# A fused decoder layer on eight cores: cross-attention biases added during copies out of PSUM, and the block mask product split in four

**Profile.** The page is one execution under the profiler, slowest core; times in us unless marked ns, Lnnn a source line. Parts: engine busy times, 40 slices in busy tenths (PEclk is TensorE's granted clock), DMA queues, the critical chain, the costliest instruction groups (busy, mean ns, idle before and its releaser), DMA issues.

```text
span 108.1 us, 2295 instructions; the slowest of 8 cores (105.2 to 108.1 us)
## 1 busy us (share of the span) xinstructions
PE 98.3 (91%) x884; PEld 72.7 (67%) x884; DVE 59.5 (55%) x149; ACT 55.6 (51%) x92; POOL 31.6 (29%) x75
## 2 busy tenths in 40 slices
PE   5769999999999899799999999999999999999900
PEld 2134656665686568575775689976999799999700
DVE  3913288976789858858679354403671445115130
ACT  4011446963875999957842566662198122211602
POOL 6999003027004404204333040400400048001340
PEclk9999999999999999999999999999999999999999
DMA  2999999100016576434100000000000000000211
GB/s 55 157 302 282 316 339 353 42 0 0 3 20 101 79 273 226 64 53 68 35 0 6 3 0 0 6 0 0 0 6 0 0 0 0 6 0 0 78 67 49
DMA packets 7474, 8.08 MB, mean 75 GB/s; under 512 B 2852, under 2 KB 6438, under 8 KB 7464
## 3 DMA queue, kind: packets, MB, share of 16 engines
q1 hardware_dynamic: 7464, 7.94, 27.1%
HBM read 6.33 MB, written 1.08 MB: 69 GB/s over the span
## 4 chain that ended last, share of the span: by engine, by line
PE 85%; DMA 5%; DVE 3%; ACT 2%; POOL 1%; issue 1%; SPq 0%; POOLq 0%
PE ps L795 41%; PE ps L1031 10%; PE ps L810 9%; DMA wqkv<-in_w_qkv 5%; PE ps L811 4%; PE ps L970 4%; PE ps L830 3%; PE ps L871 2%; PE ps L989 2%; PE ps L847 2%; PE ps L880 2%; PE ps L978 2%; PE ps L964 1%; PE ps L909 1%; PE ps L1001 1%; PE ps L886 1%
## 5 line engine op out<-in xcount | busy, mean ns | idle before, releaser
L507 POOL TENSOR_SCALAR ve<-mv 128x1 f32<-128x1 f32 x12 | 2.7, 228 | 49.7 <-DVE mv L673 49.5
L718 DVE SCALAR_TENSOR_TENSOR hf<-ps,silu 128x256 f32<-128x256 f32 x12 | 5.1, 423 | 19.5 <-ACT silu L404 19.5
L795 PE MATMUL ps<-x2f,wgate 128*128 128x128 f32 x96 | 13.0, 278 | 0.0
L404 ACT ACTIVATE silu<-ps 128x256 f32<-128x256 f32 x12 | 4.6, 383 | 15.8 <-PE ps L795 15.7
L795 PE MATMUL ps<-x2f,wup 128*128 128x128 f32 x96 | 12.7, 275 | 0.0
L795 PEld LDWEIGHTS ps<-x2f,wgate 128*128 128x128 f32 x96 | 12.0, 192 | 1.0 <-issue 0.4
L810 PE MATMUL ps<-wqkv,x_in 128*128 128x512 f32 x16 | 10.6, 748 | 1.6 <-DMA wqkv<-in_w_qkv 1.6
L795 PEld LDWEIGHTS ps<-x2f,wup 128*128 128x128 f32 x96 | 11.7, 192 | 0.0
L1031 PE MATMUL ps<-wdown,hf 128*128 128x256 f32 x48 | 11.6, 382 | 0.0
L500 POOL TENSOR_TENSOR q_stack<-qk_n,q_stack 128x512 f16<-128x512 f32 x4 | 4.8, 1203 | 20.5 <-ACT q_stack L294 20.5
L1031 PEld LDWEIGHTS ps<-wdown,hf 128*128 128x128 f32 x48 | 8.6, 190 | 1.0
(11 more groups left out here) (108 smaller groups left out, 188.9 us busy)
## 6 DMA issues: line engine op xcount, KB each, us to landing
wqkv<-in_w_qkv SPq DMA_DIRECT2D x2, 384.0 KB, 5.3
wgate<-in_w_gate SPq DMA_DIRECT2D x1, 768.0 KB, 8.0
wup<-in_w_up SPq DMA_DIRECT2D x1, 768.0 KB, 9.2
wdown<-in_w_down SPq DMA_DIRECT2D x1, 768.0 KB, 5.6
v_scratch<-v_tok SPq DMA_DIRECT2D x2, 272.0 KB, 4.5
v_heads<-v_scratch SPq DMA_DIRECT2D x16, 34.0 KB, 2.1
x_in<-in_x_feat SPq DMA_DIRECT2D x4, 128.0 KB, 5.2
ctx_in<-in_ctx_feat SPq DMA_DIRECT2D x4, 128.0 KB, 7.3
```

What stands on the lines that cost most here:

```text
L404: act.activation(silu[:, k % 2, :], ps[:, GU_BANKS[k % 2], 0:MP * P], ACT.Silu, scale=DEQUANT)\
L718: dve.scalar_tensor_tensor(flat(hf[t % 2][:, MP * m:MP * (m + 1), :]), ps[:, GU_BANKS[k % 2], MP * P:2 * MP * P], DEQUANT * DEQUANT, silu[ ...
L795: i = pe.matmul(dst, lhs, rhs, start=n == 0, stop=n == len(parts) - 1)
```

**Old kernel.**

- time, median of three: 109.55 us
- the profiled execution, its time: 110.11 us
- its span on the slowest core (others from 105.2): 108.1 us
- TensorE busy: 98.3 us, 91%
- VectorE busy: 59.5 us, 55%
- ScalarE busy: 55.6 us, 51%
- GpSimd busy: 31.6 us, 29%
- chain that ended last, share of TensorE: 85%
- first product of qkv(0) starts: 6.45 us
- last down product ends: 102.77 us

**Task.**

```python
def _L0_xattn_ref(query, key, value, Wq, bq, Wk, bk, Wv, bv):
    H, bs = (NUM_HEADS, BLOCK_SIZE)      # 16 heads, blocks of 8
    def proj(x, W, b):
        y = jnp.einsum('bsd,ed->bse', x, W) + b
        return y.reshape(B, S, H, dk).transpose(0, 2, 1, 3).reshape(B, H, nb, bs, dk)
    q, k, v = proj(query, Wq, bq), proj(key, Wk, bk), proj(value, Wv, bv)
    scores = jnp.einsum('bhnqd,bhnkd->bhnqk', q, k) / jnp.sqrt(jnp.float32(dk))
    out = jnp.einsum('bhnqk,bhnkd->bhnqd', softmax(scores), v)

x = _layernorm(x + _L0_attn_ref(x, w_qkv, w_proj))        # full attention, RMS-normalised q and k
x = _layernorm(x + _L0_xattn_ref(x, ctx_1024, ctx_1024, Wq, bq, Wk, bk, Wv, bv))
x = _layernorm(x + _L0_ffn_ref(x, w_gate, w_up, w_down))  # silu(gate) * up, integer weights times 1/127
```

**Modification.** The three bias rows are no longer multiplied in. ScalarE adds the key bias as it copies keys out of PSUM, in two instructions for a pair of sequences in place of one. VectorE takes over the copies of values and queries from ScalarE and adds their biases. For this the biases are loaded in other layouts: the value bias repeated over 128 partitions, the query and key biases one feature to a partition (4-byte elements); the two-row tiles and what prepared them go. The mask product is made as four, each for 32 output partitions, over 128 rows of contraction instead of 4. The instruction lists of all engines and the order of the loads are new; the lists of ScalarE, VectorE and GpSimd are left out below.

```diff
         wxkv = place("wxkv", [P, C, 2 * D], F32)
         wgate, wup = (place(name, [P, C, HID], F32) for name in ("wgate", "wup"))
         wdown = place("wdown", [P, M, D], F32)
-        bias = place("bias", [2, 3 * D], F32R)
-        bias_sel = place("bias_sel", [2, 1], F32)
-        ones = place("ones", [2, P], F32R)
+        bias_qk = place("bias_qk", [P, 2, C], F32)
+        bias_v = place("bias_v", [P, D], F32)
         identf = place("identf", [P, P], F32)
         identh = place("identh", [P, P], F16)
         minus_half = place("minus_half", [P, 1], F32)
-        off_block = place("off_block", [GB, NG, GB, BLK], BF16)
-        own_block = place("own_block", [GB, GB, BLK], BF16)
+        off_block = place("off_block", [P, NG, GB, BLK], BF16)
+        own_block = place("own_block", [P, GB, BLK], BF16)
 
         x_in = place("x_in", [P, NT, C, P], F32)
...
@@ -190,9 +187,10 @@
                 sp.dma_start(wqkv[:, c, :], w_qkv[:, c, :]).then_inc(sem(f"wqkv{c}"), 16)
 
             def load_bias():
-                for row in range(2):
-                    sp.dma_start(bias_raw[row:row + 1, 0:D], b_q).then_inc(sem("bias_raw"), 16)
-                    sp.dma_start(bias_raw[row:row + 1, D:3 * D], b_kv).then_inc(sem("bias_raw"), 16)
+                sp.dma_start(bias_v[:, :], b_kv[:, D:2 * D].to_broadcast([P, D])).then_inc(sem("bias"), 16)
+                for n, row in enumerate((b_q, b_kv[:, 0:D])):
+                    sp.dma_start(bias_qk[:, n, :], row.rearrange("o (c p) -> p (o c)", p=P),
+                                 allow_slow_non_contiguous=True).then_inc(sem("bias"), 16)
 
             def load_wxkv():
                 sp.dma_start(wxkv[:, :, :], w_kv).then_inc(sem("wxkv"), 16)
@@ -211,7 +209,7 @@
 
             def spread_keys():
 
-                sp.wait_ge(sem("k_t_out"), PAIRS)
+                sp.wait_ge(sem("k_t_out"), C * PAIRS)
                 sp.wait_ge(sem("k_zero"), 1)
                 for h in range(HC):
                     rows = slice(DH * h, DH * (h + 1))
@@ -239,32 +237,32 @@
                 sp.wait_ge(sem("out_ready"), t + 1)
                 sp.dma_start(out[t, :, :], x2_tok[:, t, :]).then_inc(sem("out_stored"), 16)
 
+            load_wqkv(0)
             load_x(0)
-            load_wqkv(0)
             load_wqkv(1)
-            load_bias()
             load_x(1)
             load_x(2)
+            load_wxkv()
             load_ctx(0)
-            load_wxkv()
-            load_x(3)
-            load_rows(0)
-            load_wxq()
             load_ctx(1)
-            load_rows(1)
             load_ctx(2)
             load_ffn(0)
+            load_bias()
+            load_rows(0)
+            load_x(3)
             load_ctx(3)
+            load_wproj()
+            store_values(0)
+            spread_keys()
             load_ffn(1)
-            load_wproj()
+            load_wxq()
+            load_rows(1)
+            spread_values(0)
+            store_values(1)
+            spread_values(1)
             load_rows(2)
             load_rows(3)
-            spread_keys()
             load_ffn(2)
-            store_values(0)
-            store_values(1)
-            spread_values(0)
-            spread_values(1)
             spread_values(2)
             spread_values(3)
             for t in range(NT):
...
-            def query_out(t):
-
-                act.wait_ge(sem("xq_done"), t + 1)
-                if t >= 2:
-                    act.wait_ge(sem("x_scored"), t - 1)
-                act.activation(flat(xq[:, t % 2, :, :]), ps[:, X_BANK[t], D:2 * D], ACT.Copy).then_inc(sem("xq_out"), 1)
-
             def key_out(p):
 
+                act.wait_ge(sem("bias"), 48)
                 act.wait_ge(sem("k_t_done"), p + 1)
-                act.activation(k_t_in[:, :, 2 * p:2 * p + 2, :], ps[:, KEY_BANK[p], :].rearrange("p (c t k) -> p c t k", c=C, t=2),
-                               ACT.Copy).then_inc(sem("k_t_out"), 1)
-
-            def value_out(p):
-
-                act.wait_ge(sem("v_done"), p + 1)
-                if p == 0:
-                    act.wait_ge(sem("consts"), 5)
-                act.activation(v_tok[:, 2 * p:2 * p + 2, :, 0:DH],
-                               ps[:, VALUE_BANK[p], :].rearrange("p (t h d) -> p t h d", t=2, h=H), ACT.Copy)\
-                    .then_inc(sem("v_tok"), 1)
-
-            def bias_hi_row():
-
-                act.wait_ge(sem("bias_raw"), 64)
-                act.activation(bias_hi[:, :], bias_raw[:, :], ACT.Copy).then_inc(sem("bias_hi"), 1)
+                for c in range(C):
+                    act.activation(k_t_in[:, c, 2 * p:2 * p + 2, :].rearrange("p t k -> p (t k)"),
+                                   ps[:, KEY_BANK[p], 2 * c * P:2 * (c + 1) * P], ACT.Identity, bias=bias_qk[:, 1, c:c + 1])\
+                        .then_inc(sem("k_t_out"), 1)
...
-            def bias_lo():
-
-                dve.wait_ge(sem("bias_hi"), 1)
-                dve.wait_ge(sem("consts"), 5)
-                dve.scalar_tensor_tensor(bias[:, :], f32(bias_hi[:, :]), bias_sel[:, :], bias_raw[:, :], ALU.mult, ALU.add)\
-                    .then_inc(sem("bias"), 1)
+            def value_out(p):
+
+                dve.wait_ge(sem("bias"), 48)
+                if p == 0:
+                    dve.wait_ge(sem("consts"), 2)
+                dve.wait_ge(sem("v_done"), p + 1)
+                dve.tensor_tensor(v_tok[:, 2 * p:2 * p + 2, :, 0:DH],
+                                  ps[:, VALUE_BANK[p], :].rearrange("p (t h d) -> p t h d", t=2, h=H),
+                                  heads(bias_v[:, :]).unsqueeze(1).to_broadcast([P, 2, H, DH]), ALU.add).then_inc(sem("v_tok"), 1)
+
+            def query_out(t):
+
+                dve.wait_ge(sem("xq_done"), t + 1)
+                if t >= 2:
+                    dve.wait_ge(sem("x_scored"), t - 1)
+                dve.tensor_tensor(xq[:, t % 2, :, :], ps[:, X_BANK[t], D:2 * D].rearrange("p (c t) -> p c t", c=C),
+                                  bias_qk[:, 0, :].unsqueeze(2).to_broadcast([P, C, P]), ALU.add).then_inc(sem("xq_out"), 1)
...
@@ -913,12 +898,10 @@
 
                 if t == 0:
                     pe.wait_ge(sem("wxq"), 16)
-                    pe.wait_ge(sem("bias"), 1)
                 pe.wait_ge(sem("x1_feat"), t + 1)
                 for n in range(C):
                     out_of = slice(n * P, (n + 1) * P)
-                    i = products([(bias[:, out_of], ones[:, :])]
-                                 + [(wxq[:, c, out_of], x1f[:, t % 2, c, :]) for c in range(C)],
+                    i = products([(wxq[:, c, out_of], x1f[:, t % 2, c, :]) for c in range(C)],
                                  ps[:, X_BANK[t], D + n * P:D + (n + 1) * P])
                 i.then_inc(sem("xq_done"), 1)
 
@@ -926,16 +909,13 @@
 
                 if p == 0:
                     pe.wait_ge(sem("wxkv"), 16)
-                    pe.wait_ge(sem("bias"), 1)
-                    pe.wait_ge(sem("consts"), 5)
                 else:
                     pe.wait_ge(sem("v_tok"), 1)
                 for t in (2 * p, 2 * p + 1):
                     pe.wait_ge(sem(f"ctx_in{t}"), 16)
                 for n in range(C):
                     of = slice(n * P, (n + 1) * P)
-                    i = products([(bias[:, D + n * P:D + (n + 1) * P], ones[:, :].unsqueeze(1).to_broadcast([2, 2, P]))]
-                                 + [(wxkv[:, c, of], ctx_in[:, 2 * p:2 * p + 2, c, :]) for c in range(C)],
+                    i = products([(wxkv[:, c, of], ctx_in[:, 2 * p:2 * p + 2, c, :]) for c in range(C)],
                                  ps[:, KEY_BANK[p], 2 * n * P:2 * (n + 1) * P])
                 i.then_inc(sem("k_t_done"), 1)
 
@@ -943,14 +923,12 @@
 
                 if p == 0:
                     pe.wait_ge(sem("wxkv"), 16)
-                    pe.wait_ge(sem("bias"), 1)
-                    pe.wait_ge(sem("consts"), 5)
                 else:
                     pe.wait_ge(sem("v_out"), NT)
                 for t in (2 * p, 2 * p + 1):
                     pe.wait_ge(sem(f"ctx_in{t}"), 16)
                     at = (t % 2) * D
-                    i = products([(ones[:, :], bias[:, 2 * D:3 * D])] + [(ctx_in[:, t, c, :], wxkv[:, c, D:2 * D]) for c in range(C)],
+                    i = products([(ctx_in[:, t, c, :], wxkv[:, c, D:2 * D]) for c in range(C)],
                                  ps[:, VALUE_BANK[p], at:at + D])
                 i.then_inc(sem("v_done"), 1)
 
@@ -961,9 +939,10 @@
                     pe.wait_ge(sem("masks"), 4)
                     pe.wait_ge(sem("k_heads"), 16 * HC)
                 pe.wait_ge(sem("xq_out"), t + 1)
-                pe.matmul(ps[:, X_BANK[t], :], off_block[:, :, :, :].rearrange("b g n k -> b (g n k)"),
-                          own_block[:, :, :].rearrange("b n k -> b (n k)").unsqueeze(1).to_broadcast([GB, H, G]),
-                          start=True, stop=False)
+                for g in range(NG):
```

(196 more changed lines are left out.)

**Predicted.** TensorE was taken to bound the kernel, busy 98.3 of 108.1 us, so savings there come off nearly one for one. 109.55 less 4.5 us of bias products plus 0.5 us of gaps gave about 105.5 us, range 103.8 to 107.6.

**After the run.** The edit saved 4.2% of the run time.

The changed kernel takes 105.0 us, the median, against 109.72 us for the kernel before, over all its runs: a ratio of 0.958, with a 95% interval of 0.9535 to 0.9625. The profiled execution took 105.06 us; its slowest core has a span of 103.3 us. Executions in which the cores of one die ran at a granted clock of about 0.82, as one of 114.22 us did here, are left out of every ratio.

The account below looks back on a forecast made before the run.

Parts of the forecast that it names:

- the price of a bias product: On TensorE: eight key and value bias products at 0.32 us, 2.5 us; eight query ones at 0.25 us, 2.0 us.
- The gaps: Small gaps opening on TensorE along the early chain, mostly kept shut by the new orders: estimated at 0.5 us.
- The chain: Early chain (normalise, split, turn, scores): can open small TensorE gaps, with less filler and the second key product awaiting VectorE's copy.
- The sum: Whole kernel: 109.55 us less 4.5 us of bias products plus 0.5 us of gaps, about 105.5 us.
- The mask: On TensorE: four narrow products run side by side in about the wide one's 0.31 us; no gain, no loss.
- VectorE's copies: VectorE takes two value and four query copies, about 3 us, and loses 1.0 us of bias splitting; busy 55%.
- The strongest way to the other side: Narrow masks not side by side, 2 us in all, and the early chain giving back 3 us more: 110 us.

**Why the prediction was right, and which of its steps missed.**

The main cause of the measured gain, 109.7 to 105.0 us, is that TensorE, which bounds the kernel, no longer makes the sixteen two-row bias products. With these products left out and nothing else changed the kernel took 105.4 us, a ratio of 0.958, the same as the whole change. The forecast was 105.5 us, from 4.5 us of products less 0.5 us of gaps. It was right in its cause. That the total came so close is in part luck: on the profiled cores TensorE's work fell by 8.4 us (6.5 us of it with the bias products, 0.7 us with the mask, 0.7 us in the first two projections) and it started 1.0 us earlier, while its idle time grew by 4.4 us, and these sizes nearly cancelled.

- The step that missed most: the price of a bias product was read as the distance from its start to the next product's, 0.32 and 0.25 us, 4.5 us for all. Whole units, from the start of the products for one set of keys, values or queries to the next work, show more. Waits left out, the four key and value units took 10.8 us before and 7.4 us after, the four query units 7.0 and 3.8 us, 6.5 us saved in all. With a 2-row product in the accumulation the next load of weights, which has 128 rows, begins only with its product (both at 12.95 us), and the weight loads sit idle for 0.33 us ahead of the 2-row one; with 128 rows in both the next load begins 0.11 us ahead of its product and that idle time is gone. The same products of zeros, put back into the changed kernel, made it take 107.6 us with 2 rows and 105.5 us with 128 rows. So the row count is what is dear, more than the product; that it is the change on both sides, and not the small product by itself, is read from the loads and wasn't tried apart.
- The Trainium skill, "TensorEngine Tiling (Array Packing)", Tiling Modes, Key Properties, says that changing the tiling mode drains TensorE. If a product of 2 rows counts as another mode than one of 128, which is my reading, the trace agrees: 2.75 us for a key unit with a 2-row product in each accumulation, 1.96 us with a 128-row one, 1.73 us with none.
- The gaps were put at 0.5 us and came to 4.4 us: TensorE idled for 1.7 us before and 6.1 us after between its first projection and last down product. The chain was named rightly (normalise, split, turn, scores); its size was not read off. The bias products were part of the filler that hid it. With them left out of the kernel before and nothing else changed the idle time rose from 1.7 to 4.4 us; with 2-row products put back into the changed kernel it fell from 6.1 to 2.9 us.
- The sum had nothing for the start. The first projection began 1.0 us earlier on the profiled cores, 6.45 to 5.48 us, and by the mean of all eight cores, 6.07 to 5.05 us. The new load order asks for the first half of the weights ahead of the first x, and for the biases far later. With the old order of loads but the biases late the mean was 5.70 us; the three other kernels with the new load order had 4.8 to 5.05 us. What this is worth in time by itself wasn't tried. The first two projections also ran 0.7 us shorter on the profiled core, 8.29 to 7.62 us, with no wait in either; nothing in the change is shown to cause that.
- The mask: four narrow products were forecast to run side by side for about the same time, and they do, a little better: 0.22 us from start to start in place of 0.31, and 1.08 to 1.20 us for mask and scores in place of 1.31, 0.7 us in all. With the wide product put back the fastest core's span rose by 0.4 us.
- VectorE's copies were taken as off the path, but for gaps on the early chain. In the old orders they aren't: with the new functions and the old orders the kernel took 107.7 us, 2.3 us more than with the products just left out, as TensorE waited 2.6 us for query copies that stood behind other work in VectorE's list. The new orders repay this; they add little to the gain.
- Taking the products out and putting them back don't give the same number. Left out of the kernel before they were worth 4.7 us; put back into the changed one they cost 2.6 us, though these two medians are of two series. On the fastest core both give about the same, 4.0 us (105.2 to 101.2) and 4.3 us (100.9 to 105.2). The rest is in how far the slowest core lies behind the fastest: 2.9 us in the profiled execution before, 2.4 us after, 0.7 us with the 2-row products put back. Why that last one is so small stays open.
- The strongest way to the other side, serial mask products and 3 us given back early, did not come: the masks ran side by side. The early stage did give back more than 3 us, 4.0 us before the time of 40 us, but 6.5 us of products stood against it.

**What to carry to other kernels.**

Price a small product by the whole unit around it, from its start to the first work behind the unit, with and without it; the distance to the next start leaves out the load that it exposes behind. A product that adds a bias to a full-size accumulation costs little when its contraction is padded with zeros to the rows of its neighbours: here, for sixteen, 0.5 us by the medians and 1.5 us on the fastest core, against 2.6 and 4.3 us with 2 rows. Try that before other engines are given the work, as their copies can then stand on TensorE's path (2.6 us of waits here in the old orders). And when a busy engine loses filler, look first for the chain that the filler hid.

**What the runs showed of the hardware that was not expected.**

GpSimd held VectorE up on the early chain. VectorE after, two steps of the root iteration on 32 elements, and GpSimd in the same time:

```profile
17.69 0.65 DVE L582 TENSOR_TENSOR rs_sq<-rs 128x32 f32<-128x32 f32 x1
18.38 1.09 DVE L584 SCALAR_TENSOR_TENSOR rs_u<-rs_sq,mean_sq 128x32 f32<-128x32 f32 x1
19.50 0.19 DVE L587 SCALAR_TENSOR_TENSOR rs<-rs_u,rs 128x32 f32<-128x32 f32 x1
```

```profile
17.67 0.62 POOL L497 TENSOR_TENSOR v_unit<-v_one,v_inv 128x256 f32<-128x256 f32 x1 [3.86 <-DVE v_inv L576]
18.25 1.17 POOL L473 TENSOR_TENSOR q_stack<-qk_n,q_stack 128x512 f16<-128x512 f32 x1
```

Steps that take 0.19 us otherwise took 0.65 and 1.09 us, and each ended about 0.05 us after GpSimd's instruction: 1.4 us on the chain ahead of the 1.74 us gap of TensorE at 21.80 us. The new orders put these steps side by side with GpSimd's; in the old orders they took 0.19 us each, and there the first `k_stack` overlapped GpSimd's `q_stack` and took 1.24 us, against 0.68 us after. What another order would give wasn't tried. The Trainium skill has the rule in "SBUF — State Buffer", SBUF: two separate sides: a VectorE instruction with two SBUF inputs and a GpSimd instruction that reads SBUF share a pair of ports, which the one that starts first holds for its whole instruction. The trace agrees: GpSimd's began at 17.67 and 18.25 us, VectorE's at 17.69 and 18.38 us, and VectorE's ended last.
